# Summing the attention weights: 48 columns folded to six on GpSimd, the last six added on VectorE

**Profiler page.** One profiled execution on the slowest core, in us unless ns is written; L12 is line 12 of the kernel. 1 busy time (PEld: TensorE's weight loads), 2 busy tenths in 40 slices (PEclk: granted clock), 3 DMA queues, 4 the chain that ended last, 5 costly groups with the idle time before them and its releaser, 6 DMA issues.

```text
span 1528.5 us, 46265 instructions
## 1 busy us (share of the span) xinstructions
PE 1367.0 (89%) x15839; PEld 1127.7 (74%) x15840; DVE 1072.9 (70%) x2322; ACT 925.7 (61%) x1687; POOL 711.5 (47%) x747
## 2 busy tenths in 40 slices
PE   4788888888888888567999999999999999999996
PEld 2566666666666666422888888888888888898885
DVE  5789988888888889798555555656555555656553
ACT  3677777777777776457455555555555555555553
POOL 3455555555555554201354544545454544545454
PEclk9999999999999999755999999999999999999999
DMA  4234444444434433590233232323223232323222
GB/s 159 83 122 129 122 126 122 122 122 122 123 122 126 126 100 108 165 371 23 38 52 49 50 49 46 50 45 53 46 50 49 50 49 46 52 45 51 46 51 42
DMA packets 101197, 133.79 MB, mean 88 GB/s; under 512 B 19200, under 2 KB 79776, under 8 KB 100064
## 3 DMA queue, kind: packets, MB, share of 16 engines
q1 hardware_dynamic: 73632, 93.31, 19.4%
q0 software_dynamic: 27456, 38.96, 15.5%
HBM read 72.71 MB, written 53.23 MB: 82 GB/s over the span
## 4 chain that ended last, share of the span: by engine, by line
PE 51%; issue 1%; DMA 0%; POOL 0%; ACT 0%; DVE 0%; POOLq 0%
PE pe_h L1356 25%; PE pe_y L1370 24%; PE pe_x L1338 2%; DMA rows_in<-xn_rows,idx_st 0%; POOL out_rows L1274 0%; DVE xe_T L1420 0%; ACT xe_T L1296 0%; ACT y_sb L1307 0%; POOL rows_in L1264 0%; DVE idx_st L1410 0%; POOLq L1273 0%
## 5 line engine op out<-in xcount | busy, mean ns | idle before, releaser
L1356 PE MATMUL pe_h<-xe_T,we_sb 128*128 128x256 f16 x3408 | 421.0, 274 | 9.9 <-issue 8.2
L1426 DVE TENSOR_TENSOR sq_sb<-r_sb 128x512 f32<-128x512 f32 x284 | 196.2, 691 | 316.4 <-ACT r_sb L1317 316.4
L1370 PE MATMUL pe_y<-we_sb,h_hl 128*128 x3408 | 418.2, 273 | 0.0
L1356 PEld LDWEIGHTS pe_h<-xe_T,we_sb 128*128 x3408 | 333.0, 98 | 54.4 <-issue 14.9
L1370 PEld LDWEIGHTS pe_y<-we_sb,h_hl 128*128 128x128 f16 x3408 | 333.0, 98 | 38.4 <-issue 0.2
L1264 POOL DMA_INDIRECT rows_in<-xn_rows,idx_st x146 | 146.6, 1004 | 434.0 <-PE pe_x L1338 303.8
L1274 POOL DMA_INDIRECT out_rows<-y_sb,idx_st x142 | 250.8, 1766 | 46.6 <-issue 42.9
L1317 ACT ACTIVATE r_sb<-pe_h 128x512 f32<-128x512 f32 x284 | 167.6, 590 | 160.5 <-PE pe_h L1356 160.5
L1429 DVE TENSOR_TENSOR h_hl<-sq_sb,h_hl 128x512 f16<-128x512 f32 x284 | 196.5, 692 | 21.0
L1321 ACT ACTIVATE h_hl<-r_sb 128x512 f16<-128x512 f32 x284 | 178.9, 630 | 19.6
L1307 ACT ACTIVATE y_sb<-pe_y,p_st 128x256 f32<-128x256 f32 x142 | 67.2, 473 | 176.2 <-PE pe_y L1370 169.1
(11 more groups left out here) (164 smaller groups left out, 2024.8 us busy)
## 6 DMA issues: line engine op xcount, KB each, us to landing
wp_raw<-in_w SPq DMA_DIRECT2D x64, 256.0 KB, 4.2
w_split<-wp_s SPq DMA_DIRECT2D x64, 256.0 KB, 3.4
we_sb<-w_split SPq DMA_DIRECT2D x8, 2048.0 KB, 14.9
xg<-in_x SPq DMA_DIRECT2D x16, 512.0 KB, 4.5
cg<-in_ctxT SPq DMA_DIRECT2D x16, 512.0 KB, 4.7
out_rows<-x SPq DMA_DIRECT2D x64, 128.0 KB, 2.8
xn_rows<-xn SPq DMA_DIRECT2D x64, 128.0 KB, 1.7
vw<-vw SPq DMA_DIRECT2D x32, 192.0 KB, 2.8
```

Source lines behind the costliest of these rows:

```text
L1356: i = pe.matmul(ps_h[:, c % 2, half * MT:(half + 1) * MT], weights(v, w, ci * F + f * P, P), xT[:, b, a, ci], start=(ci == 0 and w == 0 an ...
L1370: i = pe.matmul(ps_y[:, b, s, 0:D], h_hl[:, c % HR, a, half * MT + s * P:half * MT + (s + 1) * P], weights(v, w, at, D), start=(c == 0 and ...
L1426: dve.tensor_tensor(sq_sb[:, c % 2], r_sb[:, c % 2], r_sb[:, c % 2], ALU.mult).then_inc(sq_done, 1)
```

**Starting point.**

| | before |
|---|---|
| median of three runs | 1528.62 us (1527.99 to 1530.44) |
| the profiled execution | 1530.34 us |
| its span | 1528.5 us |
| busy: TensorE / VectorE / ScalarE / GpSimd | 1367.0 / 1072.9 / 925.7 / 711.5 us |

**Computes.**

```python
x = x + tanh(g_xattn[0]) * xattn(layernorm(x), ctx_1024, ...)   # x: 64 x 128 x 256
x = x + tanh(g_ffn[0]) * ffn(layernorm(x), w_g, c_fc, c_proj)   # top 2 of 8 experts

# xattn: 16 heads of 16, windows of 16 keys
scores = einsum('bhsd,bhswd->bhsw', Q, Kw) / sqrt(16)
attn = softmax(where(mask, scores, -inf))        # exp(s - max) / sum of exp(s - max)
out = einsum('bhsw,bhswd->bhsd', attn, Vw)       # then @ Wo.T + bo
```

**Patch.** GpSimd gets three tensor additions for each sequence: the 48 columns of a block are folded to 24, 12 and 6. They stand at the head of its step r for sequence r + 1. The last one writes one of two buffers `f6`. VectorE's reduction reads the six columns of `f6` in place of the 48 of `es`, and waits for the fold in place of the exponential.

```diff
+        f24, f12, f6 = sa("f24", [P, 16, 24]), sa("f12", [P, 16, 12]), sa("f6", [P, 2, 16, 6])
...
@@ GpSimd
+            def fold(k, r):
+
+                win = es[:, r % 2, :, SLOT - KW:SLOT]
+                pool.wait_ge(e_done, cnt(k, r))
+                pool.tensor_tensor(f24[:, :, :], win[:, :, 0:24], win[:, :, 24:48], ALU.add).then_inc(fold_step, 1)
+                pool.wait_ge(fold_step, 2 * r + 1)
+                pool.tensor_tensor(f12[:, :, :], f24[:, :, 0:12], f24[:, :, 12:24], ALU.add).then_inc(fold_step, 1)
+                pool.wait_ge(fold_step, 2 * r + 2)
+                if r >= 2:
+                    pool.wait_ge(sum_done, cnt(k, r - 2))
+                pool.tensor_tensor(f6[:, r % 2], f12[:, :, 0:6], f12[:, :, 6:12], ALU.add).then_inc(fold_done, 1)
...
             add_xb(0, 0)
+            fold(0, 0)
             low_part(0, 4, 0)
 
             def step(k, r):
+                if valid(k, r, -1):
+                    fold(k, r + 1)
                 for base in at(r, -1):
                     rstd_in(k, base)
...
@@ VectorE
             def sum_weights(k, r):
-                dve.wait_ge(e_done, cnt(k, r))
-                dve.tensor_reduce(esum[:, :], es[:, r % 2, :, SLOT - KW:SLOT], AX, ALU.add).then_inc(sum_done, 1)
+                dve.wait_ge(fold_done, cnt(k, r))
+                dve.tensor_reduce(esum[:, :], f6[:, r % 2], AX, ALU.add).then_inc(sum_done, 1)
```

More of the change, by code:

```diff
@@ L185, in build_kernel @@
         s_ps, mx_done, s_sub, e_done = sem("s_ps"), sem("mx_done"), sem("s_sub"), sem("e_done")
-        sum_done = sem("sum_done")
+        sum_done, fold_step, fold_done = sem("sum_done"), sem("fold_step"), sem("fold_done")
         pT_ps, pT_hi, pT_lo, rinv_done = sem("pT_ps"), sem("pT_hi"), sem("pT_lo"), sem("rinv_done")
```

**Estimate beforehand.** The loop of ScalarE and GpSimd was taken to set the attention step: 2.1 us of additions less 0.9 absorbed, 1.2 us over 64 steps, 77 us; 1528.6 + 77 = 1606 us. Predicted 1605 us, range 1570 to 1630.

**Effect.** Change in run time: +5.1%.

The changed kernel took 1606.95 us (median of four runs, 1605.54 to 1608.33) beside 1528.3 us for the kernel before in the same comparison: a ratio of 1.051, 95% interval 1.0492 to 1.0528. That is 78.7 us slower, within 2 us of the forecast.

The account below looks back on a forecast made before the run.

Parts of the forecast that it names:

- the fold stands in the loop: Attention stage: three dependent additions go on GpSimd between low piece and small operations, inside the loop of ScalarE and GpSimd.
- the loop sets the step: Attention stage: in-order ScalarE ends late, delaying its copies of the turned weights, on which VectorE and TensorE wait.
- The length of the fold: GpSimd's additions of 384, 192 and 96 elements: 1.0, 0.6 and 0.4 us, with waits 2.1 us a step.
- The loss of 1.2 us a step: Loop of ScalarE and GpSimd: 2.1 us of additions less 0.9 us absorbed leaves 1.2 us a step.
- a slack of 0.9: Loop's waits for VectorE: GpSimd ahead of var_e 0.56 us, ScalarE ahead of the exponential 0.34 us, each step.
- The number of steps and the loss per step: Attention stage: 64 steps, each losing 1.2 us, add 77 us.
- routing and experts are untouched: Stages other than attention: the change leaves routing and experts as they were.
- VectorE's saved 0.7 us would be idle time: VectorE in the attention stage: about 0.7 us a step saved on its reduction becomes idle time.
- VectorE as the engine with the least slack: Attention stage, steps of about 9.5 us: of VectorE, ScalarE and GpSimd, VectorE has the least slack.
- the best case on the other side: GpSimd fits the additions into idle time, VectorE gives back 0.4 us a step: about 1503 us; chance of faster 0.05.

**Why the prediction was right.**

**The main cause.** The kernel became 78.7 us slower because three dependent additions were put on GpSimd between its low piece and its chain to `shift2`. That stretch is part of a closed loop: ScalarE's high piece, GpSimd's low piece, the chain to `shift2`, ScalarE's normalising of the row for the experts, exponential, copies, and the next high piece. With the same additions moved behind `shift2`, and nothing else changed, the kernel took 1535.36 us in place of 1606.95: about 71.6 us are the place.

**That the fold stands in the loop, and that the loop sets the step: right.** ScalarE's wait for `shift` rose from 74.9 us in 42 steps to 147.5 us in 37, and VectorE's wait for ScalarE's copies of the turned weights from 17.0 to 86.4 us. In the changed kernel ScalarE's busy time and its wait for `shift` fill 393 of 400 us, and neither it nor GpSimd waits for VectorE in the loop.

**The length of the fold, estimated at 2.1 us from additions of 1024 and of one element: right.** The three operations had 1003, 592 and 470 ns in the mean, and it was 2.09 us from the first to the next operation in a step in which nothing disturbed them. The Trainium skill, page "GPSIMD Engine Reference", section 3.1, states about 2.6 cycles an element for a two-input operation beside a fixed cost per instruction; at the 1.2 GHz which the same section uses that is, as an estimate, 2.2 ns an element. The slope here agrees, (1003 - 592) ns over 192 elements or 2.1 ns an element.

**The loss of 1.2 us a step, 2.1 us less a slack of 0.9: right in its terms, a little small in the sum.** The slack was read from the two waits for VectorE inside the loop, 0.56 us a step ahead of `var_e` and 0.34 us ahead of the exponential. Both are 0.0 after the change. A group of four steps shows every term. It took 37.53 us before and 42.89 us after, 5.36 us more, from the same operation of one group to that of the next (the first two rows are of the kernel before, the others of the changed one):

```profile
207.65 2.14 POOL L361 TENSOR_TENSOR vw<-full,vw 128x1024 f16<-128x1024 f32 x1 [3.62 <-ACT full L443]
245.18 2.14 POOL L361 TENSOR_TENSOR vw<-full,vw 128x1024 f16<-128x1024 f32 x1 [3.62 <-ACT full L443]
```

```profile
207.41 2.14 POOL L347 TENSOR_TENSOR c_hl<-cg,c_hl 128x1024 f16<-128x1024 f32 x1 [1.66 <-ACT c_hl L451]
...
222.18 1.56 POOL L371 TENSOR_TENSOR rstd<-var_e,mhalf 128x4 f32<-128x4 f32 x1
...
236.26 0.70 POOL L387 TENSOR_TENSOR f<-f 128x96 f32<-128x96 f32 x1
236.93 0.63 POOL L418 TENSOR_TENSOR var_e<-mv,eps_t 128x1 f32<-128x1 f32 x1
...
250.30 2.13 POOL L347 TENSOR_TENSOR c_hl<-cg,c_hl 128x1024 f16<-128x1024 f32 x1 [1.66 <-ACT c_hl L451]
```

The additions are 4 x 2.09 = 8.36 us of it. Three operations of the loop got longer, a term that the forecast lacked: the third addition 0.70 us in place of 0.38, `var_e` 0.63 in place of 0.19, the group's `rstd` 1.56 in place of 1.01, together 1.31 us. They now run at the same time as VectorE's `qd`. What the loop absorbed is these waits of the kernel before, 2.14 + 0.48 + 1.11 + 0.24 = 3.97 us, or 0.99 us a step:

```profile
230.62 0.19 POOL L402 TENSOR_TENSOR var_e<-mv,eps_t 128x1 f32<-128x1 f32 x1 [2.14 <-DVE mv L912]
238.42 0.20 POOL L366 TENSOR_TENSOR var_e<-mv,eps_t 128x4 f32<-128x4 f32 x1 [0.48 <-DVE mv L772]
```

```profile
233.71 0.84 ACT L483 ACTIVATE es<-es 128x768 f32<-128x768 f32 x1 [1.11 <-DVE es L858]
242.44 0.84 ACT L483 ACTIVATE es<-es 128x768 f32<-128x768 f32 x1 [0.24 <-DVE es L858]
```

The second of them, the group's `var_e`, was left out of the forecast's slack. 8.36 + 1.31 - 3.97 is 5.70 us, 0.34 more than measured. With only the first addition in the same place a group took 37.87 us, 0.34 us more than before. There the sum is 4 x 0.96 for the addition and 0.82 for the one-column `rstd`, which took 1.36 us in place of 0.54 once in each group, less 3.97: 0.69 us, 0.35 more than measured. So two lengths of added work give the same balance, and the same third of a microsecond in four steps that the loop absorbs in some other way; where is not shown.

The whole time of the kernel with one addition, 1540.55 us or 13.3 us more than before, must not be divided by 64 to get the slack. In the profiled executions its first six steps lost 4.7 us, its last seven 2.3, and the other fifty 5.9.

**The number of steps and the loss per step: errors that offset each other.** The forecast was 64 steps at 1.2 us. Measured in the profiled executions: 1.3 us were lost ahead of the first low piece; 72.0 us in the next 56 steps (535.1 us before, 607.1 after), 1.29 each; and only 4.7 us in the last seven (45.6 before, 50.3 after), 0.7 each, as they prepare no group and are shorter. From the last low piece to the end both kernels took 898.2 us, so routing and experts are untouched, as forecast. That the sum came within 2 us is in part luck: the longer small operations were missing, the slack was too small, and the count of equal steps too large.

**That VectorE's saved 0.7 us would be idle time: right, and more strongly than was written.** With the fold kept and VectorE summing 48 columns the kernel took 1611.65 us, about 5 us more than the changed kernel, where 64 x 0.7 = 45 us would have come back had VectorE set the step.

**Where it was wrong: VectorE as the engine with the least slack.** It is the busiest engine of the stage, and the best case on the other side put the value of relieving it at 0.4 us a step, 1503 us. That price was never there: with VectorE's sum cut to 242 ns and no addition on GpSimd (the sums of the weights left out) the kernel took 1523.34 us beside 1527.25, 3.9 us less. 28.3 of 29.4 us saved in 400 us came back as waits, for ScalarE's copies and ahead of the scaling of the heads. That points to several loops of almost the same length in a step, of which a shorter operation on one engine uncovers the next; which loops they are was not measured.

**What stays open.** With the additions behind `shift2` the kernel took 1535.36 us, still 12.0 us over the one with VectorE's short sum and no additions. VectorE's `qd` takes 1193 ns there in place of 745, and the first two additions 1108 and 753 ns in place of 1003 and 592. That points to the two engines hindering each other, but no run took the overlap alone away. Nor is it shown which loop holds the step at 1523 us.

**What to carry to other kernels.**

Find the loops before pricing a move: an idle engine that another waits for in every step is not free, and an operation put ahead of what is waited for costs, in a step that this loop sets, about its full length less the waits inside the loop, which can be read off and added. Add to it what later operations of the loop lose by running beside others than before: here 1.31 us in four steps. Put added work behind the instruction that releases the other engine, not at the head of the step: here that was worth 71.6 us. A busy share of nine tenths does not make an engine the bound; check what its neighbours would do with a shorter operation, since here 0.7 us a step on VectorE, busy 356 of 400 us, was worth 3.9 us in all.

**What the runs showed of the hardware.**

GpSimd and one operation of VectorE stretch each other when they overlap: `qd`, a multiplication of f16 values in SBUF. With the additions behind `shift2` a pair of `qd` operations took 2.15 us in place of 1.41, and the f32 addition on GpSimd over the same time 1.46 us in place of 1.00. Beside other work of VectorE (the maximum and the subtraction on the scores, the statistics of a row, the scaling of the heads) the same additions kept their length: in the changed kernel the third one took 0.38 us in 27 steps and 0.70 us in the ten in which it met `qd`.

The one that starts first keeps its length, and the other ends later. Two rows of the kernel with the additions behind `shift2` show it, one of each engine:

```profile
237.05 1.01 POOL L381 TENSOR_TENSOR f<-es 128x384 f32<-128x384 f32 x1
```

```profile
237.14 1.47 DVE L804 TENSOR_SCALAR qd<-q_hl,cst 128x2048 f16<-128x2048 f16 x1
```

The addition started 0.09 us ahead and took its 1.01 us; `qd` took twice its 0.74 us and ended 0.55 us after the addition. The next addition then ended 0.45 us after that `qd`. The Trainium skill, page "SBUF — State Buffer", section "SBUF: two separate sides", says that GpSimd contends for a shared pair of ports with VectorE operations that use both of VectorE's ports or have two inputs in SBUF, and that whichever starts first holds the pair for the whole instruction while the other blocks. The trace agrees for these pairs. One case goes another way: the group's `rstd` of the changed kernel started at 222.18 us, 0.12 us ahead of a pair of `qd`, yet the pair kept its 1.41 us and `rstd` took 1.56 us in place of 1.01. Why is not shown.

TensorE's granted clock was 0.95 of full speed from 100 to 500 us before, with 347 us busy, and 0.90 after, with 320 us busy (full speed is the level of 2.4 GHz, the other is 1.2 GHz). The total of busy time does not give the clock: the kernel with one addition had 339 us busy and a clock of 0.96. In the changed kernel the lower level comes back in each group of four steps, and in the group shown it follows 5 us in which TensorE was busy 2.37. The projection of queries shows it, 395 ns a matmul before and 431 after. It did not set the time: ScalarE's `xT_hl` waited for TensorE 2.1 us in those 400 us, and for GpSimd's `shift` 147.5.

The granted clock from 100 to 500 us, before and then after, and two windows of one group of the changed kernel:

```profile
100.00:500.00 400.00, 347.41 (x5652) 271.70 (x5651) 356.39 (x753) 290.32 (x510) 203.54 (x294) 0.95 0.41 125
```

```profile
100.00:500.00 400.00, 319.88 (x4955) 248.90 (x4952) 290.92 (x655) 245.67 (x444) 262.37 (x370) 0.90 0.36 107
```

```profile
230.00:235.00 5.00, 2.37 (x49) 2.00 (x51) 2.47 (x5) 3.89 (x9) 4.91 (x4) 0.78 0.25 75
235.00:240.00 5.00, 4.41 (x29) 3.29 (x24) 4.93 (x10) 1.24 (x3) 3.33 (x7) 0.50 0.00 0
```

The columns are the window, its length, the busy time with the count of TensorE, its weight loads, VectorE, ScalarE and GpSimd, then the granted clock, the DMA share and GB/s.
